# Shared expert split around the second mixture's tiles, in one pipeline of units

**Trace summary.** The page is one execution under the profiler, slowest core; times in us unless marked ns, Lnnn a source line. Parts: engine busy times, 40 slices in busy tenths (PEclk is TensorE's granted clock), DMA queues, the critical chain, the costliest instruction groups (busy, mean ns, idle before and its releaser), DMA issues.

```text
span 841.6 us, 31470 instructions
## 1 busy us (share of the span) xinstructions
PE 809.7 (96%) x11905; PEld 704.0 (84%) x11905; DVE 609.1 (72%) x1729; ACT 555.6 (66%) x1221; POOL 475.6 (57%) x575
## 2 busy tenths in 40 slices
PE   8999998999899979999999999999999999998997
PEld 3666666666799969999999999999999999996997
DVE  7888887967466578987777777777777767653654
ACT  4898886665677767776666575756666664225774
POOL 6333443667245377877575656566574534673666
PEclk9999998999899999999999999999999999999999
DMA  6444664718344323324743101010110000345441
GB/s 167 136 126 135 209 205 136 197 58 314 98 127 142 110 77 116 115 90 124 228 145 127 34 18 34 18 34 22 30 30 16 22 3 2 105 147 159 133 130 33
DMA packets 84148, 87.37 MB, mean 104 GB/s; under 512 B 15057, under 2 KB 70552, under 8 KB 83234
## 3 DMA queue, kind: packets, MB, share of 16 engines
q1 hardware_dynamic: 74946, 68.11, 27.1%
q0 software_dynamic: 8256, 17.01, 6.4%
q10 hardware_dynamic: 800, 0.24, 0.1%
HBM read 43.13 MB, written 40.44 MB: 99 GB/s over the span
## 4 chain that ended last, share of the span: by engine, by line
PE 81%; DVE 7%; issue 5%; POOL 3%; DMA 2%; ACT 1%; SPq 0%; POOLq 0%; DVEq 0%; ACTq 0%
PE of L1386 8%; PE sf L1340 8%; PE jf L1261 7%; PE sf L1302 4%; PE mf L1288 4%; PE sf L1569 4%; PE jf L1270 4%; PE sf L1581 4%; PE sf L1652 3%; PE sf L1270 3%; DVE cmx L2027 3%; PE of L1099 3%; PE sf L1052 2%; PE mf L1367 2%; PE mf L1080 2%
## 5 line engine op out<-in xcount | busy, mean ns | idle before, releaser
L901 POOL TENSOR_TENSOR pl<-pT,ph 128x512 bf16<-128x512 f32 x128 | 146.3, 1166 | 105.3 <-DVE ph L2298 99.5
L2304 DVE TENSOR_REDUCE cmxb<-mf 128x8 bf16<-128x1024 f32 x64 | 78.2, 1221 | 44.0 <-PE mf L1367 44.0
L820 POOL DMA_INDIRECT buf<-gu,slots x64 | 63.9, 998 | 66.3 <-PE of L1099 16.8
L2027 DVE TENSOR_REDUCE cmx<-mf 128x8 bf16<-128x1024 f32 x64 | 78.0, 1219 | 5.8 <-PE mf L1080 4.7
L1840 ACT ACTIVATE pT<-sf 128x1024 f32<-128x1024 f32 x64 | 66.7, 1041 | 23.1 <-PE sf L1350 23.0
L890 POOL DMA_INDIRECT gb<-eo,slots x64 | 66.5, 1040 | 19.1 <-issue 18.5
L1340 PE MATMUL sf<-qTs,kTs 64*128 64x128 f32 x1024 | 74.4, 285 | 1.0 <-ACT pT L1840 1.0
L1722 ACT ACTIVATE pTf<-sf 128x1024 f32<-128x1024 f32 x64 | 62.5, 1020 | 12.6 <-PE sf L1059 12.1
L1340 PEld LDWEIGHTS sf<-qTs,kTs 64*128 64x128 f32 x1024 | 62.2, 187 | 6.4 <-issue 1.4
L990 POOL DMA_INDIRECT out<-rows x47 | 46.2, 983 | 31.7 <-issue 18.7
L1261 PE MATMUL jf<-wo,oT 128*128 128x128 f32 x496 | 62.9, 280 | 0.0
(11 more groups left out here) (365 smaller groups left out, 2696.9 us busy)
## 6 DMA issues: line engine op xcount, KB each, us to landing
buf<-zero SPq DMA_DIRECT2D x12, 516.0 KB, 7.5
rows<-buf SPq DMA_DIRECT2D x47, 129.0 KB
buf<-zero SPq DMA_DIRECT2D x22, 256.0 KB, 3.7
eo<-zero SPq DMA_DIRECT2D x22, 256.0 KB
ctxT<-in_ctxP SPq DMA_DIRECT2D x24, 192.0 KB, 2.9
rows<-buf SPq DMA_DIRECT2D x71, 64.0 KB, 2.0
gu<-in_gu SPq DMA_DIRECT2D x4, 1024.0 KB, 7.2
kept<-kTs SPq DMA_DIRECT2D x6, 512.0 KB, 3.7
```

The source lines that it names most:

```text
L820: nc.gpsimd.indirect_dma_start(out=buf0[:, :], out_offset=bass.IndirectOffsetOnAxis(ap=slots0[:, k, b:b + 1], axis=0), in_=xna0[:, b, :], ...
L901: nc.gpsimd.tensor_tensor(pl[h][:, :, c, :], pT[h][:, :, c, :], ph[h][:, :, c, :], ALU.subtract)\
L2027: nc.vector.reduce_max(to, mf[:, :, :].rearrange("p c (j k) -> p c j k", j=QH), AX.X)\
L2304: nc.vector.reduce_max(cmx1[b % 2][:, :].rearrange("p (r k) -> p r k", r=2)[:, :, 4 * h:4 * h + 4], M1p[:, :, :].rearrange("p r (c k) -> p ...
```

**Starting point.**

- time, median of 3 runs: 840.62 us (839.64 to 842.73)
- profiled execution: own time, span: 843.3 us, 841.6 us
- TensorE busy: 809.7 us, 96%
- VectorE, ScalarE, GpSimd busy: 609.1, 555.6, 475.6 us
- TensorE busy, 680 to 690 us (attention): 10.00 of 10.00 us
- TensorE busy, 760 to 780 us: 17.58 of 20.00 us
- TensorE busy, 820 to 841.6 us: 15.98 of 21.60 us
- granted clock, 820 to 841.6 us: 0.94 of full speed

**Reference program.**

```python
x = x + L0_xattn(layernorm(x)); x = x + L0_ffn(layernorm(x)); x = x + L1_xattn(layernorm(x))
x = x + L1_ffn(layernorm(x))

def L1_ffn(x, w_router, gate_up_proj, down_proj, w_gate, w_up, w_down):   # E = 16, H = 128, F = 256
    logits = x @ w_router.T
    _, top_idx = top_k(logits, 1)
    scores = sigmoid(logits) * one_hot(top_idx, E)
    gate, up = split(einsum('eth,ehf->etf', scores.T[:, :, None] * x, gate_up_proj))
    expert_out = einsum('etf,efh->eth', up * silu(gate), down_proj)
    shared = silu(x @ w_gate.T) * (x @ w_up.T) @ w_down.T
    return shared + expert_out.sum(axis=0)
```

**Patch.** Ranks inside an expert are now added to a fixed region of the buffer (`region1`, `CAP1 = NB * P + P` rows for each expert), so a batch's slots no longer need the counts of all experts, and 28 of the 32 batches are scattered during attention and its end, one a step. The scattered row holds no x (520 bytes a token). Once the counts are known, 16 stores put one block of filler rows behind each expert's last row, and a table gives each tile its first row. The shared expert's batches and the tiles form one order of 79 units: 16 batches, then 47 tiles with 4 batches between, then 12 batches. All units share the gate banks, and from unit 8 on two output banks. A tile's output is copied into the place of its input and scattered to a DRAM scratch by token; when all 47 have landed, the scratch is read in four loads of 512 KB, summed with x by GpSimd and VectorE, and stored.

```diff
+def unit_order():
+    order, b = [("batch", n) for n in range(FIRST_SHARED)], FIRST_SHARED      # FIRST_SHARED, BETWEEN = 16, 9
+    for t in range(TILES1):
+        order.append(("tile", t))
+        if t % BETWEEN == BETWEEN - 1 and t < TILES1 - BETWEEN:
+            order.append(("batch", b))
+            b += 1
+    return order + [("batch", n) for n in range(b, NB)]
 # SyncE
+                def pad_experts():
+                    sp.wait_ge(slots_ready, PADS_READY)
+                    for e in range(E1):
...
+                        sp.dma_start(buf1[bass.ds(row, P), :], zero[:, 0, :]).then_inc(zeroed[1], 16)
+                def experts_down(k):
...
+                    sp.dma_start(down1[:, es, :, :], a["dn"][:, es, :, :]).then_inc(weights_loaded, 16)
+                def fetch_sorted(t):
+                    if t == 0:
+                        sp.wait_ge(slots_ready, TILES_READY)
+                        sp.wait_ge(zeroed[1], 16 * (NZERO[1] + E1))
+                        sp.wait_ge(M1.scattered, 16 * NB)
...
+                    sp.dma_start(xs1[t % XRING], buf1[bass.ds(row, P), :]).then_inc(M1.xs_in[t % XSEMS], 16)
...
+                for r in range(YSEMS):
+                    sp.wait_ge(M1.y_out[r], 16 * len(range(r, TILES1, YSEMS)))
+                for g in (0, 2, 1, 3):
+                    fetch_results(g)
...
+                for b in (NB - 2, NB - 1):
+                    sp.wait_ge(summed[1], 3 + b - NB + 2)
+                    store_results(b, b + 1)
 # GpSimd, inside attention and behind it
+                        for n in sent_at(b):
+                            send(n)
...
-                for b in range(NB):
-                    if b == 0 or b == NSLOT:
-                        pool.wait_ge(slots_ready, NROUNDS + 1 + b // NSLOT)
-                    pool.wait_ge(M1.sy_done, b + 1)
-                    nc.gpsimd.indirect_dma_start(
-                        out=buf1[:, :], out_offset=bass.IndirectOffsetOnAxis(ap=slot[2][:, b:b + 1], axis=0),
...
+                for n in range(4):
+                    g, bs, c = n // 2, slice(n * QH, (n + 1) * QH), slice(n % 2 * QH, n % 2 * QH + QH)
...
+                    nc.gpsimd.tensor_tensor(results[g][:, c, :], results[g][:, c, :], x[:, bs, :], ALU.add).then_inc(summed[0], 1)
 # TensorE
+                    for i in range(6, NUNITS + BEHIND):
+                        kind, n = unit_at(i + 3)
+                        if kind == "tile":
+                            tile_across(n)
+                        kind, n = unit_at(i)
+                        if kind == "tile":
+                            tile_gate(n)
+                        elif kind == "batch":
+                            shared_gate(n)
+                        kind, n = unit_at(i - BEHIND)
+                        if kind == "tile":
+                            tile_down(n)
+                        else:
+                            shared_down(n)
...
-                pe.wait_ge(slots_ready, NROUNDS + 3)
-                warm(SCATTER_WARM, bank[0])
-                pe.wait_ge(M1.scattered, 16 * NB)
-                warm(LOAD_WARM, bank[0])
 # VectorE, in keep_ranks, every four batches of attention
-                    link(tt(wk[:, 0:QH, :], rkq1[:, :, :], oh1[:, c, :], ALU.mult))
-                    link(nc.vector.reduce_sum(v3[:, c], wk[:, 0:QH, :], AX.X))
+                    make_slots1(q, rkq1[:, :, :])
 # VectorE, behind attention
+                    for i in range(4, NUNITS + BEHIND):
+                        if 4 <= i <= 12:
+                            tile_experts(i - 4)
+                        if i < NUNITS:
+                            product(i)
+                        if i == NUNITS + BEHIND - 2:
+                            add_results()
...
+                        kind, n = unit_at(i + 4)
+                        if kind == "tile":
+                            scale(n)
```

More of the change, by code:

```diff
@@ L270 @@
 RING = 8
[L271 to L274, removed]
+SENT = DM + 2
+W1 = SENT + DM
+SCORE, ID = DM, DM + 1
+CAP1 = NB * P + P
+ZROW1 = E1 * CAP1
+SURPLUS = TILES1 - NB
+XRING, YSEMS, XSEMS = NB, 8, 6
 DEEP = 4
 BEHIND = 3
+FIRST_SHARED, BETWEEN = 16, 9
+LATE = 2 * CB * UC + 2 * CB * P + NH * D1 + NCH * DM
 XPARTS = 4
@@ L294, in shared_before, with sent_at, unit_at, down_before @@
     return b - 4 if b >= 8 else 2 if b >= 6 else b - 2
+PADS_READY, TILES_READY = NROUNDS + NQD + 1, NROUNDS + NQD + 2
+FIRST_SENT = 2 * QH + 2
+def sent_at(b):
+    if b < FIRST_SENT:
+        return ()
+    if b < LAST - 1:
+        return (b - FIRST_SENT,)
+    return tuple(range(LAST - 1 - FIRST_SENT + 2 * (b - LAST + 1), LAST + 1 - FIRST_SENT + 2 * (b - LAST + 1)))
+def unit_order():
[6 more added lines that the diff above has]
+    return order + [("batch", n) for n in range(b, NB)]
+UNITS = unit_order()
+NUNITS = len(UNITS)
+PLACE = {u: i for i, u in enumerate(UNITS)}
+GROUP = NB // 4
+OWN_BANKS = FIRST_SHARED - 8
+def unit_at(i):
+    return UNITS[i] if i < NUNITS else ("none", 0)
+def down_before(i):
+    if i < OWN_BANKS:
+        return shared_before(i)
+    return i - 4 if i < OWN_BANKS + 2 else i - 2
 def within(t, n):
@@ L311, in build @@
         rows = sb("rows", [P, NB, W1])
-        x = rows[:, :, DM:2 * DM]
+        x = rows[:, :, SENT:W1]
         qpadf = rows[:, :, 0:DM].rearrange("p (u j) n -> p u j n", j=QH)
@@ L334, in build @@
         wv0 = sb("wv0", [DC, DM])
[L335 to L338, removed]
+        late = sb("late", [P, LATE])
+        at = [n * CB * UC for n in range(3)]
+        wk1, wv1 = [late[:, at[n]:at[n + 1]].rearrange("p (u c) -> p u c", u=CB) for n in range(2)]
+        wq1 = late[:, at[2] + 2 * CB * P:LATE - NCH * DM]
+        wo1 = late[:, LATE - NCH * DM:LATE].rearrange("p (c d) -> p c d", c=NCH)
         bo1 = sb("bo1", [P, DM])
         xn = [sb(f"xn{p}", [P, DM]) for p in range(2)]
-        ctxT = [sb(f"ctxT{p}", [P, CB, P]) for p in range(2)]
+        ctxT = [late[:, at[2] + p * CB * P:at[2] + (p + 1) * CB * P].rearrange("p (u c) -> p u c", u=CB) for p in range(2)]
         va1 = [[sb(f"va1{p}{n}", [P, NH, D1 + 1], BF16) for n in "hl"] for p in range(2)]
@@ L428, in build @@
         ysb = [rows[:, 2 * NCH + X0 + r, 0:DM] for r in range(Y0)]
-        xs1 = [rows[:, r, :] for r in range(XRING)]
+        xs1 = [rows[:, r, 0:SENT] for r in range(XRING)]
         stage = [qT[r // 2][:, 4 * (r % 2):4 * (r % 2) + 4, :].rearrange("p c n -> p (c n)") for r in range(DEEP)]
-        sg1 = [kT[r // 2][:, 2 * (r % 2):2 * (r % 2) + 2, :] for r in range(DEEP)]
         xsT1 = [xsT[r // 2][:, r % 2, :] for r in range(DEEP)]
@@ L434, in build @@
         sgs = [t[:, :, :] for t in sg] + [pT[1][:, r, 0:2, :] for r in range(2)]
-        ysb1 = [rows[:, XRING + r, 0:DM] for r in range(YRING)]
         W0 = F0 + 2
@@ L443, in build @@
         xnFT = dn[:, :, :, :].rearrange("p e c d -> p (e c) d")
+        down1 = late[:, 0:E1 * 2 * DM].rearrange("p (e c d) -> p e c d", e=E1, c=2)
+        results = [gu[:, 2 * g:2 * g + 2, :].rearrange("p e f -> p (e f)").rearrange("p (b d) -> p b d", b=GROUP) for g in range(4)]
         b2r = dn[:, 0:E0 // 2, :, :].rearrange("p e c d -> p (e c) d")
@@ L492, in build @@
         odds_done = sem("odds_done")
-        sel_ready, rank_ready = sem("sel_ready"), sem("rank_ready")
+        sel_ready, rank_ready, out_stored = sem("sel_ready"), sem("rank_ready"), sem("out_stored")
+        summed = [sem(f"summed_{n}") for n in ("pool", "dve")]
         slots_ready = sem("slots_ready")
@@ L506, in __init__ @@
                 self.xt_evac = sem(f"xt_evac_{n}")
[L507 to L511, removed]
+                self.y_out = [sem(f"y_out{n}{p}") for p in range((Y0, YSEMS)[n])]
                 if n == 0:
+                    self.h_full, self.h_done = sem("h_full"), sem("h_done")
+                    self.y_full, self.y_evac = sem("y_full"), sem("y_evac")
                     self.w_in = sem("w_in")
                     return
-                self.h_act = sem("h_act")
                 self.scaled = sem("scaled")
@@ L584, in _ @@
                 weights = ((wq1, "wq1"), (wk1, "wk1"), (wv1, "wv1"), (wo1, "wo1"))
-                late = ((bo1, "bo1"), (rw[1], "rw1"), (rb0, "rb0"), (rev, "rev"), (base0, "base0"), (rowno, "rowno"),
+                late = ((bo1, "bo1"), (rw[1], "rw1"), (rb0, "rb0"), (rev, "rev"), (base0, "base0"), (region1, "region1"), (rowno, "rowno"),
                         (tiota, "tiota"), (ids, "ids"), (rw[0], "rw0"), (triw, "tri"), (cellc, "cellc"))
-                zeros = [[(buf, r, min(ZR * P, rows - r) // P) for r in range(0, rows, ZR * P)]
-                         for buf, rows in ((buf0, ZROW), (buf1, NT1 * P))]
+                zeros = [[(buf, r, min(ZR * P, last - r) // P) for r in range(first, last, ZR * P)]
+                         for buf, first, last in ((buf0, 0, ZROW), (buf1, ZROW1, ZROW1 + SURPLUS * P))]
                 outputs = [(eo0, r, min(ZR * P, ZROW + P - r) // P) for r in range(0, ZROW + P, ZR * P)]
@@ L740, in _ @@
```

(251 more changed lines are left out.)

111 lines of the change are left out of this document (33 added, 78 removed).

**After the run.** Run time went up by 5.7%.

The changed kernel takes 888.77 us (888.6 to 891.45) against 840.38 us before in the same comparison: ratio 1.0574, 95% interval 1.0556 to 1.0593. It is 48 us slower. The profiled execution has a span of 889.5 us.

A forecast was written before the change was run, and what follows sets the result against it. TensorE was taken as nearly full behind attention, except for a hole on the path that sets the end. Minus 11.3, plus 4.5 at the tiles' start, plus 2 at the end: about minus 5 us, 836 us (831 to 845).

The forecast's parts named there:

- the 79 units keep their pace of 1.34 us a batch: Shared expert batches and tiles behind attention: no product is removed, so TensorE's pace of 1.34 us a batch stays.
- The hole: TensorE's wait between shared expert and expert tiles, from 754.94 to 767.57 us: hidden work replaces it, saving 11.3 us.
- The start of the tiles: Attention's end and first tile: 3.5 us stall plus 1 us for slot work and scatters, 4.5 us given back.
- my 3.5 us: At tile 0: its address, load and scaling come late for TensorE's transpose at unit 13, a stall of 3.5 us.
- The 1 us: At attention's end: slot work of VectorE and scatters of GpSimd cost 1 us more.
- The end: Behind the last tile: scatter, four overlapping loads (perhaps 8 us), sums and stores make the end 2 us longer.
- The way to a slower result that I named: Scatters delay GpSimd in attention, 0.3 us in each of 22 steps; serial end loads and stores add 4 us: 846 us.

**Why the prediction missed.**

**The main cause.** I forecast 836 us and the kernel took 888.77 us. The step that failed is "the 79 units keep their pace of 1.34 us a batch", and with it the tiles' 1.45 us, taken over from the kernel before without a word: I put any change of pace at nothing. Units with a tile took 2.55 us. VectorE did "product of unit i, copy of an output, scaling of the tile of unit i+4", and TensorE did "transpose of that tile, gates of unit i+1". So gates, silu, product, copy, scaling and transpose ran one behind the other, in a ring that closes once for each tile. In the kernel before, the scaling of tile t+1 stood ahead of the product of tile t-2, and two rounds of gates could be under way. With the scaling moved ahead of the product, and nothing else, the changed kernel took 839.83 us instead of 888.77 us: this ring is the whole loss. With the scaling moved to the end of the turn in the kernel before, and nothing else, that kernel took 891.98 us instead of 840.95 us. I had read the pace from a trace whose instruction order the diff replaces; the new order stood in the diff, in the loops of VectorE and TensorE.

**The hole.** I took 11.3 us off for the wait between the two stages of the kernel before (the last scatter's landing, a load, filler products). It went: with 22 scatters between 400 and 700 us TensorE is busy for 299.99 of these 300 us, as before, and with the scaling ahead of the product it is busy without a gap from 742 to 829 us.

**The start of the tiles.** I gave 4.5 us back: 3.5 us for the wait for the first tile, and 1 us for slot work and scatters at attention's end. With the ring opened (the scaling ahead of the product), the start measured 7.0 us: the gates of the 17th unit begin at 741.81 us, against 734.84 us in the kernel before. TensorE stood for 4.1 us, near my 3.5 us. The 1 us did not show: the gates of the 13th unit began at 728.80 us, against 729.32 us before. Two things were missing from the sum. The 16 stores of filler rows are issued one after another by SyncE over 9.2 us, and the last lands at 731.75 us, 1.9 us behind the tile's address (729.85 us); in the chain the tile's load follows it. So the wait was near my figure for another reason than mine: I had the address as what comes last. And behind the wait the clock granted to TensorE was 0.50 of full speed from 734 to 740 us, which is the lower of its two levels, 1.2 and 2.4 GHz: eight gate instructions took 1.71 us instead of 0.89 us for two units, so about 1.4 us more for each. The Trainium skill (TensorE: Matmul & The Clock Gate, Part 1: The HAM clock gate) has the clock at half rate after idling, and the trace agrees. In the kernel before, filler products ran in the wait between the stages, and the granted clock was 1.00 over 756 to 768 us; the change removed them with that wait. That fillers would have kept the clock up in the new wait is not shown. With 20 batches ahead of the first tile instead of 16, and the ring open, the wait and the fall of the clock went, and the kernel took 835.35 us (840.21 us before, in the same comparison).

**The end.** I gave back 2 us for scatter, loads, sums and stores behind the last tile. With the ring opened, the last gate piece starts 10.0 us ahead of the span's end (829.42 of 839.4 us), against 8.3 us in the kernel before (833.32 of 841.6 us): 1.7 us. The four overlapping loads took 7.4 us, where I had 8 us. The term held.

So the sum without the ring is minus 11.3, plus 7.0, plus 1.7, about minus 2.6 us. The kernel with the opened ring measured 1.1 us less than the kernel before, within the noise (2.7 us less to 1.2 us more), and 2.2 us less by the spans of the profiled executions; that agrees. The idea of the change was worth little as placed, and 5 us (835.35 against 840.21 us) with the first tile four batches later; one line of order cost 49 us.

The way to a slower result that I named, delays inside attention and loads behind stores at the end, did not occur: the 22 scatters left TensorE as busy as before in attention, and with the ring opened the four loads were issued from 822.5 to 823.8 us, ahead of the first store at 828.2 us.

**What to carry to other kernels.**

When two software pipelines are merged, write down for each engine the order of its steps with their unit numbers, and follow every wait around until it comes back: if a step for unit i+4 stands behind a step of unit i on one engine and ahead of a step of unit i+1 on the next, every unit pays the whole circle. The sign in this profile was that all engines were partly idle at once and the chain repeated the same short pieces of several engines with a fixed period of 2.55 us; moving one instruction decided it. A pace that is read from a trace belongs to the instruction order that it was measured with.

**What the runs showed of the hardware.**

In the changed kernel with the scaling ahead of the product, TensorE stood still for 4.1 us, and its next two units, from 734.4 to about 740 us, ran at about half speed: 1.71 us for a gate piece of 0.89 us, and 0.85 us for a down piece of 0.45 us. The wait of 4.1 us thus cost about 6.9 us. In the same kernel four DMAs of 512 KB that were issued within 1.3 us landed 7.4 us later each, with stores beside the last of them, against 4.0 us for a load of that size in the kernel before. Sixteen stores of 65 KB, issued by SyncE with row numbers computed at run time, took it 9.2 us, more than half a microsecond each.
